# Recommendation model (DLRM) on one core: chunk 2's third and fourth layer placed ahead of chunk 3's last features and pairs, splits and third-layer products placed anew

### What is the reference?

```python
# B = 512 samples, 13 dense inputs, 26 tables of 12500 x 128
x = dense
for w, b in bottom:                 # 13 -> 512 -> 256 -> 128
    x = relu(x @ w + b)
feats = tables[t][indices[t]]       # for each of the 26 tables
T = concatenate([x[None], feats]).transpose(1, 0, 2)   # (B, 27, 128)
Z = einsum('bie,bje->bij', T, T)    # Gram matrix of each sample
R = Z[:, TRIU_I, TRIU_J]            # its 351 pairs above the diagonal
x = concatenate([x, R], axis=1)     # (B, 479)
for w, b in top:                    # 479 -> 1024 -> 1024 -> 512 -> 256 -> 1
    x = relu(x @ w + b)             # sigmoid instead of relu in the last one
```

### What does the change do?

The loop of passes runs twice instead of three times, and the third pass (chunk 2's second to fourth layer, chunk 3's features, pairs and first layer) is written out in an order of its own. In it the third layer's products start ahead of feature group 5, the third layer is finished ahead of feature group 7, and the third sums' transposes, the second Gram product and the fourth layer (in the bank `feat_ps[0]`) come ahead of the turned pairs and the first layer of chunk 3. VectorE and ScalarE follow in the same order. In the two passes left in the loop, the third layer's first six products move between the last features, the transposes and the second Gram product, and two instead of four of them stay behind the turned pairs. Ahead of the loop, VectorE's low parts of the second layer's weights are placed anew, and the first layer of chunks 0 and 3 puts the first half's transposes ahead of the low products of the second half (`first_alone`). No product is added or left out.

```diff
...
+        fourth_early = feat_ps[0]
...
@@ -459,6 +460,19 @@
+            c = CHUNKS - 2
+            bottom_feature(c + 1)
+            features(c + 1, 0)
+            features(c + 1, 2)
+            relu_hi(h2h[:, 0:4, :], 0, 2 * c + 2)
+            features(c + 1, 4)
+            gram_out(c + 1)
+            relu_hi(h2h[:, 4:8, :], 1, 3 * c + 2)
+            features(c + 1, 6)
+            relu_hi(h3h[:, :, :], 1, 3 * c + 3)
+            pairs(c + 1)
+            relu_hi(h1h[:, 0:4, :], 0, 2 * c + 3)
+            relu_hi(h1h[:, 4:8, :], 1, 3 * c + 4)
...
@@ -600,31 +614,34 @@
             cut(W2)
+            cut(W2 + 1, 0, 2)
             features(0, 5)
-            cut(W2 + 1)
+            cut(W2 + 1, 2, 4)
+            cut(W2 + 2, 0, 3)
             features(0, 7)
-            cut(W2 + 2)
+            cut(W2 + 2, 3, 4)
+            cut(W2 + 3)
             gram_out(0)
             turn_blocks(0)
-            cut(W2 + 3)
+            cut(W2 + 4)
+            cut(W2 + 5, 0, 2)
             pairs(0)
-            cut(W2 + 4)
-            cut(W2 + 5)
-            cut(W2 + 6)
+            cut(W2 + 5, 2, 4)
 
             dve.wait_ge(xp_stored[0], DMA)
             add_bias(0, 1, xpart[:, 0:BANK])
-            cut(W2 + 7)
+            cut(W2 + 6)
             add_bias(1, 1, xpart[:, BANK:2 * BANK])
             relu_lo(h1l[:, 0:4, :], h1h[:, 0:4, :], 0, 1)
             relu_lo(h1l[:, 4:8, :], h1h[:, 4:8, :], 1, 1)
+            cut(W2 + 7)
             cut(W3)
             cut(W3 + 1)
...
-            with dve.Fori(0, CHUNKS - 1) as c:
+            with dve.Fori(0, CHUNKS - 2) as c:
...
@@ -646,6 +663,26 @@
+            c = CHUNKS - 2
+            features(c + 1, 1)
+            features(c + 1, 3)
+            add_bias(0, 2 * c + 2, b1[:, 0:BANK])
+            relu_lo(h2l[:, 0:4, :], h2h[:, 0:4, :], 0, 2 * c + 2)
+            add_bias(1, 2 * c + 2, b1[:, BANK:2 * BANK])
+            features(c + 1, 5)
+            relu_lo(h2l[:, 4:8, :], h2h[:, 4:8, :], 1, 3 * c + 2)
+            third_sums(c)
+            features(c + 1, 7)
+            relu_lo(h3l[:, :, :], h3h[:, :, :], 1, 3 * c + 3)
+            gram_out(c + 1)
+            turn_blocks(c + 1)
+            last_layer(c, fourth_early)
+            pairs(c + 1)
+            dve.wait_ge(xp_loaded, DMA * (c + 1))
+            add_bias(0, 2 * c + 3, xpart[:, 0:BANK])
+            add_bias(1, 2 * c + 3, xpart[:, BANK:2 * BANK])
+            relu_lo(h1l[:, 0:4, :], h1h[:, 0:4, :], 0, 2 * c + 3)
+            relu_lo(h1l[:, 4:8, :], h1h[:, 4:8, :], 1, 3 * c + 4)
...
@@ -734,43 +772,47 @@
-            def first_and_last(c, before):
+            def first_alone(c):
 
                 pe.wait_ge(pair_hi, c + 1)
-                first_layer(0, c)
-                if before is not None:
-                    pe.wait_ge(third_read, before + 1)
-                    turn(1, sums3[:, :], 3 * before + 2)
-                first_layer(1)
+                first_with_hi(0)
+                pe.wait_ge(pair_lo, c + 1)
+                first_with_lo(0)
+                first_with_hi(1)
                 pe.wait_ge(sum_read[0], CHUNKS + 2 * c + 1)
                 turn(0, sums[:, 0:BANK], 2 * c)
-                if before is not None:
-                    fourth_layer(before)
+                first_with_lo(1)
                 pe.wait_ge(sum_read[1], CHUNKS + 2 * c + 1)
                 turn(1, sums[:, BANK:2 * BANK], 3 * c)
 
-            def fourth_steps(first, end):
-                return layer(gram_ps[1][:, 0:n4], (h3h, h3l), (w4h, w4l), slice(0, n4), range(first, end), K3)
-
-            def fourth_layer(c):
+            def first_and_last(c, before):
+
+                pe.wait_ge(pair_hi, c + 1)
+                first_with_hi(0)
+                pe.wait_ge(pair_lo, c + 1)
+                first_with_lo(0)
+                pe.wait_ge(third_read, before + 1)
+                turn(1, sums3[:, :], 3 * before + 2)
+                first_with_hi(1)
+                first_with_lo(1)
+                pe.wait_ge(sum_read[0], CHUNKS + 2 * c + 1)
+                turn(0, sums[:, 0:BANK], 2 * c)
+                fourth_layer(before)
+                pe.wait_ge(sum_read[1], CHUNKS + 2 * c + 1)
+                turn(1, sums[:, BANK:2 * BANK], 3 * c)
+
+            def fourth_steps(first, end, bank=None):
+                return layer((gram_ps[1] if bank is None else bank)[:, 0:n4], (h3h, h3l), (w4h, w4l), slice(0, n4), range(first, end), K3)
+
+            def fourth_layer(c, bank=None):
                 pe.wait_ge(turn_lo[1], 1 + 3 * c + 3)
                 pe.wait_ge(w_lo, PARTS * (W4 + 1))
-                fourth_steps(0, 3 * K3).then_inc(fourth_full, 1)
+                fourth_steps(0, 3 * K3, bank).then_inc(fourth_full, 1)
 
             def third_layer(first, end):
                 return layer(gram_ps[0][:, :], (h2h, h2l), (w3h, w3l), slice(0, n3), range(first, end), K2)
 
-            def second_and_third(c):
-
-                nxt = c + 1
-
-                def rows(half, first, end):
-                    for k in range(first, end):
-                        if half == 0:
-                            if k == 4:
-                                pe.wait_ge(turn_lo[1], 1 + 3 * c + 1)
-                            pe.wait_ge(w_lo, PARTS * (W2 + k + 1))
-                        second_layer(half, k, k + 1)
+            def second_to_fourth_feature(c, nxt, rows):
 
                 pe.wait_ge(turn_lo[0], 1 + 2 * c + 1)
                 rows(0, 0, 3)
@@ -787,23 +829,67 @@
                 rows(1, 2, 4)
                 features(nxt, 4)
                 gram(nxt, 0)
+
+            def rows_of(c):
+
+                def rows(half, first, end):
+                    for k in range(first, end):
+                        if half == 0:
+                            if k == 4:
+                                pe.wait_ge(turn_lo[1], 1 + 3 * c + 1)
+                            pe.wait_ge(w_lo, PARTS * (W2 + k + 1))
+                        second_layer(half, k, k + 1)
+
+                return rows
+
+            def second_and_third(c):
+
+                nxt = c + 1
+                rows = rows_of(c)
+                second_to_fourth_feature(c, nxt, rows)
                 rows(1, 4, 6)
                 features(nxt, 5)
                 rows(1, 6, 8)
                 features(nxt, 6)
+
+                pe.wait_ge(w_lo, PARTS * (W3 + 4))
+                pe.wait_ge(gram_act, c + 2)
+                pe.wait_ge(turn_lo[0], 1 + 2 * c + 2)
+                third_layer(0, 3)
                 pe.wait_ge(sum_read[1], CHUNKS + 2 * c + 2)
                 turn(1, sums[:, BANK:2 * BANK], 3 * c + 1)
                 features(nxt, 7)
+                third_layer(3, 6)
                 gram(nxt, 1)
-
-                pe.wait_ge(w_lo, PARTS * (W3 + 4))
+                third_layer(6, 3 * K2 // 2)
+                pe.wait_ge(turn_lo[1], 1 + 3 * c + 2)
+                third_layer(3 * K2 // 2, 22)
+                turn_pairs(nxt)
+                third_layer(22, 3 * K2).then_inc(third_full, 1)
+
+            def second_to_fourth(c):
+
+                nxt = c + 1
+                rows = rows_of(c)
+                second_to_fourth_feature(c, nxt, rows)
+                rows(1, 4, 8)
                 pe.wait_ge(gram_act, c + 2)
                 pe.wait_ge(turn_lo[0], 1 + 2 * c + 2)
-                third_layer(0, 3 * K2 // 2)
+                third_layer(0, 4)
+                features(nxt, 5)
+                pe.wait_ge(sum_read[1], CHUNKS + 2 * c + 2)
+                turn(1, sums[:, BANK:2 * BANK], 3 * c + 1)
+                third_layer(4, 3 * K2 // 2)
+                features(nxt, 6)
                 pe.wait_ge(turn_lo[1], 1 + 3 * c + 2)
-                third_layer(3 * K2 // 2, 20)
+                third_layer(3 * K2 // 2, 3 * K2).then_inc(third_full, 1)
+                features(nxt, 7)
+                pe.wait_ge(third_read, c + 1)
+                turn(1, sums3[:, :], 3 * c + 2)
+                gram(nxt, 1)
+                fourth_layer(c, fourth_early)
                 turn_pairs(nxt)
-                third_layer(20, 3 * K2).then_inc(third_full, 1)
+                first_alone(nxt)
 
             def last_second(c):
 
@@ -925,10 +1011,11 @@
             turn_pairs(0)
             keep_warm(4, turn_ps[0])
             pe.wait_ge(w_lo, PARTS * (W1 + 3))
-            first_and_last(0, None)
-            with pe.Fori(0, CHUNKS - 1) as c:
+            first_alone(0)
+            with pe.Fori(0, CHUNKS - 2) as c:
                 second_and_third(c)
                 first_and_last(c + 1, c)
+            second_to_fourth(CHUNKS - 2)
             last_second(CHUNKS - 1)
 
             third_half(0, 12, 24).then_inc(third_full, 1)
```

(17 more changed lines are left out.)

### Where does the old version spend its time?

How to read it: one execution, slowest core, us unless ns; L and a number is a source line. 1 busy time by engine, 2 the same in 40 slices (tenths; PEclk the granted TensorE clock), 3 DMA queues, 4 the chain that set the end, 5 groups by cost and what they waited for, 6 DMA issues and landing times.

```text
span 181.7 us, 4331 instructions
## 1 busy us (share of the span) xinstructions
PE 164.8 (91%) x1807; PEld 129.7 (71%) x1807; DVE 86.7 (48%) x179; ACT 53.0 (29%) x79; POOL 102.5 (56%) x111
## 2 busy tenths in 40 slices
PE   6899977988896989889999997999999799999983
PEld 5645434866764867768898885888888688888982
DVE  2623168986898971352462313456141434602322
ACT  0043095529314812212132212123212212201114
POOL 3777777777777777777777777777772000000000
PEclk9955899999998899999999999999999999999998
DMA  1999999655999722222252232225221000000000
GB/s 40 235 257 226 247 364 385 222 176 122 338 372 292 269 62 58 51 60 56 51 171 55 46 58 55 46 55 160 60 58 29 0 0 0 0 0 0 0 4 0
DMA packets 9879, 21.25 MB, mean 117 GB/s; under 512 B 2943, under 2 KB 4486, under 8 KB 9868
## 3 DMA queue, kind: packets, MB, share of 16 engines
q1 hardware_dynamic: 6146, 13.31, 22.4%
q0 software_dynamic: 3488, 7.30, 17.6%
q10 hardware_dynamic: 234, 0.48, 1.0%
HBM read 19.51 MB, written 1.57 MB: 116 GB/s over the span
## 4 chain that ended last, share of the span: by engine, by line
PE 74%; DVE 14%; POOL 3%; issue 3%; DMA 3%; ACT 1%; DVEq 0%; POOLq 0%
PE sum_ps L706 24%; PE gram_ps L706 14%; DVE w_lo L480 6%; PE gram_ps L691 6%; PE turn_ps L734 5%; PE sum_ps L885 4%; PE feat_ps L679 4%; POOL gathered L279 3%; DMA gathered<-in_L_rec_emb_tables,rows 3%; PE sum_ps L716 2%; PE sum_ps L717 2%; PE sum_ps L721 2%; PE gram_ps L875 2%; DVE sums L513 2%; PE sum_ps L875 2%
## 5 line engine op out<-in xcount | busy, mean ns | idle before, releaser
L279 POOL DMA_INDIRECT gathered<-in_L_rec_emb_tables,rows x104 | 100.6, 967 | 31.9 <-issue 30.5
L706 PE MATMUL sum_ps<-w_hi,h_hi 128*128 128x512 f32 (+1 forms) x72 | 30.2, 420 | 0.0
L403 ACT ACTIVATE h_hi<-turn_ps 128x512 fp32r<-128x512 f32 (+1 forms) x21 | 12.2, 579 | 54.7 <-PE turn_ps L734 54.7
L706 PE MATMUL sum_ps<-w_lo,h_hi 128*128 128x512 f32 (+1 forms) x72 | 27.9, 388 | 0.0
L706 PE MATMUL sum_ps<-w_hi,h_lo 128*128 128x512 f32 (+1 forms) x72 | 27.9, 388 | 0.0
L480 DVE TENSOR_TENSOR w_lo<-w_raw,w_hi 128x256 fp32r<-128x256 f32 (+1 forms) x68 | 23.7, 420 | 5.6 <-ACT w_hi L368 5.6
L487 DVE COPY feat<-feat_ps 128x256 f32<-128x256 f32 (+2 forms) x16 | 8.5, 528 | 26.0 <-PE feat_ps L679 26.0
L519 DVE SCALAR_TENSOR_TENSOR h_lo<-turn_ps,h_hi 128x512 fp32r<-128x512 f32 (+1 forms) x21 | 14.0, 665 | 13.4 <-ACT h_hi L403 13.4
L368 ACT ACTIVATE w_hi<-w_raw 128x1024 fp32r<-128x1024 f32 (+1 forms) x17 | 16.8, 1049 | 6.7 <-DMA w_raw<-in_L_rec_tw 6.7
L679 PE MATMUL feat_ps<-ident,gathered 128*128 128x128 f32 x104 | 15.9, 274 | 1.9 <-ACT feat L380 1.0
L706 PE MATMUL gram_ps<-w_hi,h_hi 128*128 128x512 f32 (+1 forms) x48 | 16.9, 352 | 0.1
(11 more groups left out here) (90 smaller groups left out, 194.9 us busy)
## 6 DMA issues: line engine op xcount, KB each, us to landing
w_raw<-in_L_rec_tw SPq DMA_DIRECT2D x4, 1024.0 KB, 8.3
w_raw<-in_L_rec_tw SPq DMA_DIRECT2D x6, 512.0 KB, 5.9
gathered<-in_L_rec_emb_tables,rows POOLq DMA_INDIRECT x104, 2.9
xpart<-xpart_dram SPq DMA_DIRECT2D x3, 512.0 KB, 3.3
b<-in_L_rec_tb SPq DMA_DIRECT2D x2, 512.0 KB, 11.3
xpart_dram<-share_stage SPq DMA_DIRECT2D x2, 512.0 KB, 9.7
bw1s<-in_L_rec_bw SPq DMA_DIRECT2D x1, 512.0 KB
xpart_dram<-sums SPq DMA_DIRECT2D x1, 512.0 KB
```

What stands on the lines that cost most here:

```text
L279: pool.indirect_dma_start(out=gat[:, k, :], out_offset=None, in_=all_rows, in_offset=bass.IndirectOffsetOnAxis(ap=rows[:, col:col + 1], ax ...
L403: act.activation(dst, turn_ps[half][:, 0:width].rearrange("p (k b) -> p k b", b=P), ACT.Relu).then_inc(turn_hi[half], 1)
L706: m = pe.matmul(dst, h[part == 2][:, k, :], w[part == 1][:, k, cols], start=step == 0, stop=step == 3 * count - 1)
```

### How long did it take before?

| | |
|---|---|
| time, median of 3 runs | 183.39 us (182.97 to 184.12) |
| the profiled execution: its time, its span | 183.46 us, 181.7 us |
| PE busy | 164.8 us (91%) |
| DVE busy | 86.7 us (48%) |
| ACT busy | 53.0 us (29%) |
| POOL busy | 102.5 us (56%) |
| mean granted clock of TensorE | 0.959 |
| chain that ended last | PE 74%, DVE 14%, POOL 3%, issue 3%, DMA 3%, ACT 1% |

### Did it help?

The edit cost 2.3% of the run time.

| | before | changed |
|---|---|---|
| time, median of 4 runs | 183.18 us (182.90 to 184.12) | 187.69 us (186.70 to 189.08) |
| ratio | | 1.023 (95% interval 1.018 to 1.028) |
| the profiled execution: its time, its span | 183.46 us, 181.7 us | 189.08 us, 187.2 us |
| mean granted clock of TensorE in it | 0.959 | 0.942 |

The four runs of the changed kernel took 186.70 and 186.84 us (mean granted clock 0.959) and 188.53 and 189.08 us (0.942); the slowest of them is the one profiled.

A forecast was written before the change was run, and what follows sets the result against it. TensorE was taken as the bound in the passes. From 183.4 us, less 1.5 (loop passes) and 0.5 (start), plus 3.2 (last pass) gave 184.6 us; 0.6 us for the clock made 185.2 us, range 183.2 to 187.2.

The forecast's parts named there:

- right in its direction: Whole kernel: slower by over 1% at 0.48, within 1% at 0.44, faster by over 1% at 0.08.
- the new order of the written-out pass: Last pass: about 1.8 us idle before the pairs plus further waits, less 1.07 us removed; loses about 3.2 us.
- TensorE's two waits in each pass of the loop: Passes 0 and 1: third-layer products close both holes, about 0.3 us given back; gain 2 x 0.75 = 1.5 us.
- 0.5 us gained at the start: Ahead of the first pairs: six split quarters moved into VectorE's idle time, first sums added earlier; 0.5 us gained.
- holes cost clock: Last pass: its holes may lower the granted clock, about 1.6 us lost, at four chances in ten; 0.6 us added.

### Why was the prediction right in its direction and too small?

The main cause of the measured 4.5 us is the third pass, taken out of the loop and put into an order in which TensorE waits: it takes 35.23 us instead of 32.02 us. With this pass as the only change the kernel took 2.5% more (1.025, 1.021 to 1.029), 4.6 us; with it put back into the loop and everything else of the change kept, 181.36 us, 1.1% less than before. Each half costs when done alone: leaving the loop in the old order 3.4 us, the new order, kept in the loop, 4.0 to 5.2 us in each of three passes of the trace. In the traced run, the slowest of four, a fall of TensorE's clock in the first pass comes on top.

- The forecast had the new order of the written-out pass lose 3.2 us, since the third layer no longer covers the way from Gram product to pairs. The mechanism is right: 3.21 us by the trace, with waits of 1.40 us for the pairs (1.8 us forecast), 0.58 us for their high part (0.9), 0.66 us for the third sums (0.6) and 0.78 us for the last sums (0.8 to 1.1). It was read from the durations of one chain, and the chain held: from the end of the Gram product to the end of the pair copy 3.23 us before and 3.25 us after, which the fourth layer's 1.43 us cannot cover. That the total agrees so closely is in part luck: the waits come to 3.63 us, 2.56 us more than the 1.07 us before, and the other 0.65 us is a term that the forecast did not have, as TensorE was busy for 31.60 us in that pass instead of 30.88 us, with the same products.

- The prediction gave no term at all to writing the pass out, as if it cost nothing, and this step failed. The kernel before with its third pass written out in the old order took 1.8% more (1.013 to 1.024), 3.4 us; in its trace TensorE stands idle for 1.67 us in the middle of a sum, and the profile names no engine and no transfer that it waits for. Written out in the order of the loop passes, the changed kernel took 186.31 us against 181.36 us in the loop, with an idle stretch of 2.17 us of the same kind and a granted clock of 0.72 over the 6 us behind it. That the engine waits for its instructions there is inferred: the larger instruction queue brings 11 packets instead of 8, and the profile names no other releaser. In the changed kernel no such stretch is seen; its TensorE waits for data in that pass for 3.63 us, and a wait for instructions can hide there. So the two costs do not add up: 3.4 us for writing out, 3.2 us by the trace for the order, 4.6 us for both. With the order alone put back to that of the loop the changed kernel was still 1.3% slower than before (1.010 to 1.015).

The Trainium skill, Runtime: NRT & Kernel Launch, section Instruction fetch mechanics, says that instructions come in blocks of 16 KiB, over a queue of the engine's own, and that the cost of crossing a block's end is mostly hidden. The three packets more are 0.05 MB, which agrees with the size of a block; if the idle stretches of 1.67 and 2.17 us are waits for instructions, as inferred, the cost was not hidden there.

- The forecast had TensorE's two waits in each pass of the loop (0.46 us for the second layer's sums, 0.61 us for a feature copy) close and about 0.3 us come back, a gain of 0.75 us a pass. This was right: the second pass went from 32.75 to 31.94 us, 0.81 us, with no wait left at either place, while the first product on the turned pairs starts 0.51 us after the product ahead of it, instead of 0.22 us. With the new places of the third layer's products alone, in all three passes, the kernel took 181.14 us, 2.2 us less by the ratio.

- The forecast had 0.5 us gained at the start, and this step failed: nothing was gained. The second layer of the first pass starts 1.45 us sooner, counted from the second Gram product of chunk 0, but TensorE then needs chunk 1's first odd feature copy. The forecast counted 20 split quarters (6.79 us) ahead of it on VectorE; the change puts four more there, those of the second layer's last weights (`cut(W2 + 7)`), and the 24 take 8.13 us. That 1.34 us takes back nearly all that was saved: from the Gram product to the feature transposes behind that copy the two kernels take 23.09 us and 22.98 us, and TensorE's wait for the copy grows from 0.88 to 2.66 us. With the new splits and the new first layer alone the kernel took 0.6% more (0.1 to 1.0%), 1.0 us; its traced run does not show where. Beside the new places, with three passes in the loop, the same front cost 0.2 us (181.36 against 181.14 us).

- The forecast feared that holes cost clock and put 0.6 us for it on the last pass. The price was put in the wrong place: in the third pass the granted clock stayed at 1.00. It fell in the first pass: after 2.90 us in which TensorE was busy for 0.24 us it stood at 0.50, the 1.2 GHz level, for 5.30 us. The nine products behind the wait took 3.84 us (2.08 us in the second pass), the transposes 0.85 us (0.44), the next six products 1.79 us (1.39): 2.57 us lost. The fear itself had ground: with the order of the written-out pass put into all three passes, the clock fell behind the waits for the pairs in two of them, to 0.78 over 7.2 us and 0.77 over 7.3 us. These are the pieces of the chain of waits in the changed kernel, first pass and second:

```profile
68.03 3.84 PE sum_ps L743 x9
71.87 0.85 PE turn_ps L772 x4
72.72 1.79 PE sum_ps L743 x6
...
102.45 2.08 PE sum_ps L743 x9
104.53 0.44 PE turn_ps L772 x4
104.97 1.39 PE sum_ps L743 x6
```

The Trainium skill, TensorE: Matmul & The Clock Gate, section What's actually happening, tells of a gate that lets half or all of the pulses through, at 1.2 or 2.4 GHz, by how busy the array was; the 0.50 behind the idle stretch agrees with it. But the fall is not certain: with the new splits and the new first layer alone TensorE waited 2.24 us at the same place and the clock stayed at 1.00.

Summed from the parts run alone, by their ratios: 4.6 us for the written-out pass, 1.0 us for the front (the new splits and chunk 0's new first layer), less two thirds of the 2.2 us that the third layer's places gain in three passes, 4.1 us in all, against 4.2 us by the ratio of the changed kernel (2.3%). That it comes out so close is not proof, as the front can be put at 0.2 us as well. The prediction's terms were 3.2 us, -0.5 us for the front, -1.5 us for the places and 0.6 us for the clock, 1.8 us in all. Against these sums it lacked 1.4 us for the written-out pass, which had no term for leaving the loop, and 1.5 us at the front, where the 0.5 us was not gained.

Open: why the kernel with only the written-out pass is 4.6 us slower by its times where its traced third pass is 3.2 us longer; where the other 1.7 us of the 3.4 us of writing out go (in its traced run the start came 0.8 us later and the store of the output took 1.0 us longer, neither of which the edit explains); and in how many runs the clock falls in the first pass. The four runs of the changed kernel took 186.70 and 186.84 us at a mean granted clock of 0.959, and 188.53 and 189.08 us at 0.942; that the fall seen in the slowest is what parts the two pairs fits these numbers, but the other three were not traced.

### What carries over to other kernels?

Before work is moved ahead of a chain that hands over between engines (here the copies and the transposition from the Gram product to the pairs: about 3.2 us), add up what is left beside the chain; if it is shorter, the bound engine waits, however well the pass was filled before. Time that is saved ahead of a wait that another engine sets is not saved, and a longer wait can lower the matmul clock behind it. Taking one pass out of a loop is a change by itself: try it in the old order first, so that its cost is not mistaken for that of the new order.

### What did the runs show of the hardware?

- In three of five kernels with passes written out TensorE stood idle in mid-stream, for 1.67, 2.17 and 1.7 us, the first time that the code there came up, with nothing in the profile to wait for. Of the five kernels that keep three passes in the loop one shows such a stretch, 0.96 us, in the first pass; the larger instruction queue has 8 packets there, and 11 or 14 in those with passes written out.
- Much the same wait of TensorE was followed by either level of the clock: at one place 2.24 us in one kernel by a granted clock of 1.00 and 2.66 us in another by 0.50 for 5.30 us; at a place just before it 2.68 us by 1.00 and 2.74 us by 0.55 in the 2.90 us from 64.50 us on.
